# Four-head attention: pair sums joined on VectorE, one denominator product per query group, new step orders

## What was changed

A step `join g p` on VectorE adds the two pair sums of a group and a pair of heads; `fold g p` adds the 64 rows of the tail chunk onto the first 64 rows of that sum. One group of four products with ones (`den g 0`, one per head) then takes the place of three for each query group. SyncE waits once for each part of q and k instead of ahead of every copy. The step lists of the four-head stage have a new order on all engines: on TensorE the transposed scores of both groups now stand ahead of all `pv` and `den` steps, and the end is `proj 0, qkx 1, qka 1, qka 0, proj 1` where `qka 0` now reads x2, after `sum2 0`. The fillers change: five ahead of `max` steps instead of seven, and three new ones ahead of the first scores of the next layer.

```diff
--- before.py
+++ after.py
@@ -74,6 +74,7 @@
 PICKS = 6 * 1 + 1
 QUERIES = [(CHUNKS[of[0]][0], sum(CHUNKS[of[-1]]) - CHUNKS[of[0]][0]) for of in QUERY_CHUNKS]
 WIDEST = max(wide for _, wide in QUERIES)
+JOINED = (0, 1)
 
 RESIDUAL = [(0, 15), (15, H)]
 INPUT_ROWS = [[(0, PH)], [(0, 16), (16, PH)], [(0, PH)]]
@@ -90,7 +91,8 @@
 
 FILL = {"load": 8, "stats": 2, "hn": 11,
         ("row", 2, 0): 6, ("behind", 2, 0): 2,
-        ("max", 1, 1): 2, ("max", 0, 1): 2, ("max", 1, 2): 2, ("max", 0, 2): 1}
+        ("max", 1, 0): 1, ("max", 0, 0): 1, ("max", 0, 1): 1, ("max", 1, 1): 1, ("max", 0, 2): 1,
+        ("scores", 2, 0): 3}
 
 COLS = {}
 
@@ -127,32 +129,33 @@
 
 
 FOUR_PE = """
-q A, k B, vT C, max 0 0 A, max 1 0 B, max 1 1 C, max 0 1 D, max 1 2 A, max 0 2 B, sk 0 C, sq 0 D, max 1 3 A,
-row 0 0 B, max 2 0 C, max 2 1 D, max 2 2 A, st 0 0 2 B, max 3 0 C, st 0 0 0 D, max 3 2 B, st 0 0 1 A, max 3 1
-C, st 0 0 3 D, max 3 3 B, max 0 4 A, row 0 1 C, max 2 3 D, st 0 0 4 B, max 0 3 A, st 0 1 3 C, max 2 4 D, st 0
-1 2 B, max 3 4 A, st 0 1 1 C, max 1 4 D, st 0 1 0 B, st 0 1 4 A, row 1 1 C, pv 0 1 D, den 0 1, pv 0 2, den 0
-2, den 0 0, pv 0 3, pv 0 4, pv 0 0, st 1 1 1 A, row 1 0 C, st 1 1 3 B, st 1 1 0 D, proj 0 A, st 1 0 3 C, st 1
-1 2 B, st 1 0 2 D, st 1 0 0 A, st 1 0 1 C, qka 0 B, st 1 1 4 D, st 1 0 4 A, den 1 1 C, pv 1 2, den 1 0, den 1
-2, pv 1 1, pv 1 0, pv 1 4, pv 1 3, qkx 1 B, qka 1, proj 1 C
+q A, k B, vT C, max 1 2 A, max 1 0 B, max 0 0 C, max 0 1 D, max 1 1 A, max 0 2 B, sq 0 C, sk 0 D, max 1 3 A,
+max 1 4 B, row 0 0 C, max 2 0 D, max 2 2 A, st 0 0 1 C, max 2 1 B, st 0 0 0 D, max 3 1 A, st 0 0 2 C, max 3 0
+B, st 0 0 3 D, max 3 2 A, max 0 4 C, st 0 0 4 B, max 0 3 D, row 0 1 A, max 2 4 C, max 3 4 B, row 1 0 D, st 0 1
+0 A, st 0 1 1 C, max 2 3 D, st 1 0 1 B, st 0 1 3 A, st 0 1 2 C, max 3 3 B, st 1 0 4 A, st 1 0 0 D, row 1 1 B,
+st 1 0 3 C, st 1 0 2 A, st 1 1 2 B, st 1 1 4 D, st 1 1 0 C, st 0 1 4 A, st 1 1 3 B, st 1 1 1 D, pv 0 3 C, pv 1
+0 A, pv 0 4, pv 0 2, pv 0 0, den 0 0, pv 1 4, pv 0 1, den 1 0, pv 1 3, pv 1 1, pv 1 2, proj 0 C, qkx 1 B, qka
+1, qka 0 C, proj 1 A
 """
 
 
 FOUR_ACT = """
-q, k, vT, sk 0, sq 0, row 0 0, ex 0 0 2, ex 0 0 0, ex 0 0 1, ex 0 0 3, row 0 1, ex 0 0 4, ex 0 1 3, ex 0 1 2,
-ex 0 1 1, ex 0 1 0, row 1 1, ex 0 1 4, ex 1 1 1, row 1 0, ex 1 1 3, ex 1 1 0, ex 1 0 3, ex 1 1 2, ex 1 0 2, ex
-1 0 0, ex 1 0 1, qkh 0, ex 1 1 4, ex 1 0 4, qkh 1
+q, k, vT, sq 0, sk 0, row 0 0, ex 0 0 1, ex 0 0 0, ex 0 0 2, ex 0 0 3, ex 0 0 4, row 0 1, row 1 0, ex 0 1 0,
+ex 0 1 1, ex 1 0 1, ex 0 1 3, ex 0 1 2, ex 1 0 4, ex 1 0 0, row 1 1, ex 1 0 3, ex 1 0 2, ex 1 1 2, ex 1 1 4,
+ex 1 1 0, ex 0 1 4, ex 1 1 1, ex 1 1 3, qkh 1, qkh 0
 """
 
 
 FOUR_DVE = """
-low q, low k, max 0 0, max 1 0, max 1 1, max 0 1, max 1 2, max 0 2, max 1 3, max 2 0, max 2 1, max 2 2, max 3
-0, max 3 2, max 3 1, max 3 3, max 0 4, max 2 3, max 0 3, max 2 4, max 3 4, max 1 4, den 0, att 0, sum2 0, sum
-1 1 0, sum 1 1 1, sum 1 0 1, sum 1 0 0, stack 0, den 1, att 1, sum2 1, stack 1
+low q, low k, max 1 2, max 1 0, max 0 0, max 0 1, max 1 1, max 0 2, max 1 3, max 1 4, max 2 0, max 2 2, max 2
+1, max 3 1, max 3 0, max 3 2, max 0 4, max 0 3, max 2 4, max 3 4, join 0 0, fold 0 0, max 2 3, max 3 3, sum 1
+0 0, join 0 1, sum 1 0 1, fold 0 1, sum 1 1 1, sum 1 1 0, join 1 0, join 1 1, fold 1 0, fold 1 1, den 0, att
+0, den 1, att 1, sum2 0, stack 1, sum2 1, stack 0
 """
 
 
 FOUR_POOL = """
-sum 0 0 0, sum 0 0 1, sum 0 1 1, sum 0 1 0
+sum 0 0 0, sum 0 0 1, sum 0 1 0, sum 0 1 1
 """
 
 
@@ -463,6 +466,7 @@
         picks_zero, picks_ready = sem("picks_zero"), sem("picks_ready")
         hi_of = {n: sem(f"{n}_hi_ready") for n in ("q", "k")}
         stacked = {h: sem(f"stacked{h}") for h in MOVED}
+        joined, folded = ([[sem(f"{n}{g}{p}") for p in range(2)] for g in range(2)] for n in ("joined", "folded"))
         summed = [[[sem(f"summed{g}{t}{i}") for i in range(2)] for t in range(2)] for g in range(2)]
         hi_ready = {n: [sem(f"qk{n}{p}_hi_ready") for p in range(2)] for n in (2, 3)}
         stack_ready = {n: sem(f"qk{n}_stack_ready") for n in (2, 3)}
@@ -577,15 +581,16 @@
             for n in range(2):
                 sp.dma_start(conv_f[:, n], conv_w[n]).then_inc(conv_loaded[n], 16)
 
+            known = set()
             for h in MOVED:
-                for at, (q_part, k_part) in zip(STACK_AT, STACK_ROWS):
-                    first, second = PARTS_OF[q_part], PARTS_OF[k_part]
-                    sp.wait_ge(hi_of["q"], 1)
-                    sp.wait_ge(hi_of["k"], 1)
-                    if q_part == "q lo":
-                        wait_drained(sp, ("q",))
-                    if k_part == "k lo":
-                        wait_drained(sp, ("k",))
+                for at, of in zip(STACK_AT, STACK_ROWS):
+                    first, second = (PARTS_OF[part] for part in of)
+                    for part in of:
+                        if part not in known and part[2:] == "hi":
+                            sp.wait_ge(hi_of[part[0]], 1)
+                        elif part not in known:
+                            wait_drained(sp, (part[0],))
+                        known.add(part)
                     src = qk_parts[h * HD:(h + 1) * HD, first:second + 1:second - first, :]
                     sp.dma_start(stacks[at * HD:(at + 1) * HD, :, h, :].bitcast(F32), src.bitcast(F32))\
                         .then_inc(stacked[h], 16)
@@ -983,6 +988,26 @@
                 v.tensor_reduce(nrm[0:rows, h, c:c + 1], t.ap[0:rows, :, 0:NH], AX.XY, ALU.max, negate=True)\
                     .then_inc(t.drained, 1)
 
+            def join(g, p):
+
+                at, wide = QUERIES[g]
+                first, second = (pair_sums[:, i, 2 * p:2 * p + 2, at:at + wide] for i in range(2))
+                for i in range(2):
+                    dve.wait_ge(summed[g][p][i], 1)
+                v.tensor_tensor(second, first, second, ALU.add).then_inc(joined[g][p], 1)
+
+            def fold(g, p):
+
+                at, wide = QUERIES[g]
+                if g in JOINED:
+                    dve.wait_ge(joined[g][p], 1)
+                else:
+                    dve.wait_ge(summed[g][p][1], 1)
+                wait_drained(dve, ("st", g, p, NC - 1))
+                second = pair_sums[0:TAIL, 1, 2 * p:2 * p + 2, at:at + wide]
+                v.tensor_tensor(second, second, probs[0:TAIL, NC - 1, 2 * p:2 * p + 2, at:at + wide], ALU.add)\
+                    .then_inc(folded[g][p], 1)
+
             def denominators(g):
 
                 wide = QUERIES[g][1]
@@ -1134,7 +1159,8 @@
                                        ALU.mult, ALU.subtract).then_inc(t.drained, 1)
 
             for step in FOUR_DVE:
-                {"low": low, "max": top, "sum": lambda *of: add_pair(v, dve, *of), "den": denominators, "att": normalise,
+                {"low": low, "max": top, "sum": lambda *of: add_pair(v, dve, *of), "join": join,
+                 "fold": fold, "den": denominators, "att": normalise,
                  "sum2": project, "stack": lambda g: stack(2, g)}[step[0]](*step[1:])
             dve.wait_ge(pool_set, POOL_SET)
             for step in LATE_DVE:
@@ -1334,16 +1360,15 @@
 
                 at, wide = QUERIES[g]
                 t, first, last = begin_acc(("den", g, i))
-                if i < 2:
-                    for p in range(2):
-                        pe.wait_ge(summed[g][p][i], 1)
-                    part, rows = pair_sums[:, i, :, at:at + wide], 128
-                else:
-                    for p in range(2):
-                        wait_drained(pe, ("st", g, p, NC - 1))
-                    part, rows = probs[0:TAIL, NC - 1, :, at:at + wide], TAIL
+                slot = 1 if g in JOINED else i
+                for p in range(2):
+                    if slot:
+                        pe.wait_ge(folded[g][p], 1)
+                    else:
+                        pe.wait_ge(summed[g][p][0], 1)
+                part = pair_sums[:, slot, :, at:at + wide]
                 for h in range(HEADS):
-                    ins = mm(t.ap[h * HD:(h + 1) * HD, 1, 0:wide], ones[0:rows, 0:HD], part[:, h, :], start=first, stop=last)
+                    ins = mm(t.ap[h * HD:(h + 1) * HD, 1, 0:wide], ones[:, 0:HD], part[:, h, :], start=first, stop=last)
                 if last:
                     ins.then_inc(t.full, 1)
 
```

## What the kernel has to compute

```python
# L0: bilinear attention with 1x1 convolutions, added to x
# L1 (the layer of the change), per image, C = 128, N = 576, 4 heads, Ch = 32
h = group_norm(x.reshape(B, C, N), 8 groups) * w + b
q, k, v = (einsum('oc,bcn->bon', w_, h) + b_ for each of q, k, v)    # then split in 4 heads
attn = softmax(einsum('bhcn,bhcm->bhnm', q, k) / sqrt(Ch), axis=-1)
out = einsum('bhnm,bhcm->bhcn', attn, v)
x = x + einsum('oc,bcn->bon', p_w, out) + p_b
# L2: x = alpha * (one-head attention with 16 channels for q and k) + x
# L3: two 3x3 convolutions + BN + ReLU (one followed by position attention, one by channel
#     attention), concatenated, and a 3x3 convolution from 256 to 128 channels
```

## The kernel as it stood

| | us |
|---|---|
| median of 3 runs | 110.3 (109.89 to 111.55) |
| profiled execution, its own time | 110.18 |
| span of its slowest core | 108.3 |
| spans of the 8 cores | 106.5 to 108.3 |
| TensorE busy | 98.8 (91%) |
| VectorE busy | 64.3 (59%) |
| ScalarE busy | 55.1 (51%) |
| GpSimd busy | 58.2 (54%) |

### Profiler output for the unedited kernel

How to read it: one execution, slowest core, us unless ns; L and a number is a source line. 1 busy time by engine, 2 the same in 40 slices (tenths; PEclk the granted TensorE clock), 3 DMA queues, 4 the chain that set the end, 5 groups by cost and what they waited for, 6 DMA issues and landing times. The chain is left out here.

```text
span 108.3 us, 2002 instructions; the slowest of 8 cores (106.5 to 108.3 us)
## 1 busy us (share of the span) xinstructions
PE 98.8 (91%) x646; PEld 72.5 (67%) x646; DVE 64.3 (59%) x147; ACT 55.1 (51%) x128; POOL 58.2 (54%) x68
## 2 busy tenths in 40 slices
PE   6998999999899999998959899999889999999980
PEld 2686646647776522763743678997678968899970
DVE  4034552977899505476577219951785545967970
ACT  4046707504589920987279840234558685621310
POOL 8999227999439799019899999700000003404200
PEclk9999999999999999999999999999999999999999
DMA  3783900196894000000000000000000000000003
GB/s 64 160 329 84 362 5 0 37 217 158 161 196 167 0 6 0 0 3 6 0 3 0 0 0 6 0 0 0 0 0 0 0 6 0 0 3 0 0 0 109
DMA packets 2313, 5.64 MB, mean 52 GB/s; under 512 B 320, under 2 KB 1088, under 8 KB 2304
## 3 DMA queue, kind: packets, MB, share of 16 engines
q1 hardware_dynamic: 2160, 5.42, 18.0%
q10 hardware_dynamic: 144, 0.10, 0.5%
HBM read 3.90 MB, written 0.29 MB: 39 GB/s over the span
## 5 line engine op out<-in xcount | busy, mean ns | idle before, releaser
L538 POOL TENSOR_TENSOR probs<-late_pads 128x192 f32<-128x192 f32 (+2 forms) x6 | 4.2, 709 | 27.0 <-DVE late_pads L1067 22.4
L863 ACT ACTIVATE stacks<-probs 128x312 fp32r<-128x312 f32 (+2 forms) x12 | 4.5, 396 | 10.3 <-POOL probs L538 5.7
L564 POOL TENSOR_TENSOR pair_sums<-probs 128x768 f32<-128x768 f32 x4 | 7.3, 1835 | 3.7 <-ACT probs L787 3.7
L1155 PE MATMUL ps_A<-ones 128*128 128x512 bf16 x23 | 7.3, 467 | 1.1 <-DVE minus_half L902 1.1
L673 POOL TENSOR_TENSOR wino_l<-conv_f,wino_h 128x384 fp32r<-128x384 f32 x6 | 6.0, 998 | 0.6 <-issue 0.5
L1092 DVE TENSOR_TENSOR stacks<-probs,stacks 128x312 fp32r<-128x312 f32 (+2 forms) x12 | 5.3, 468 | 1.7 <-ACT stacks L863 1.5
L612 POOL MEMSET stacks<- 32x2304 f32 (+1 forms) x3 | 6.0, 2012 | 0.2
L663 POOL TENSOR_TENSOR wino_h<-late_pads,conv_f 128x384 fp32r<-128x384 f32 x6 | 6.0, 997 | 0.2
L664 POOL TENSOR_TENSOR late_pads<-late_pads,conv_f 128x384 f32<-128x384 f32 x6 | 6.0, 999 | 0.0
L1493 PE MATMUL ps_C<-stacks,wino_h 128*128 128x288 f32 x33 | 6.0, 305 | 0.0
L673 POOL TENSOR_TENSOR wino_l<-late_pads,wino_h 128x384 fp32r<-128x384 f32 x6 | 5.9, 998 | 0.0
(11 more groups left out here) (297 smaller groups left out, 278.1 us busy)
## 6 DMA issues: line engine op xcount, KB each, us to landing
conv_f<-conv_w SPq DMA_DIRECT2D x4, 576.0 KB, 5.8
stacks<-qk_parts SPq DMA_DIRECT2D x9, 144.0 KB, 2.9
wts<-weights SPq DMA_DIRECT2D x1, 909.0 KB, 5.2
wts<-weights SPq DMA_DIRECT2D x1, 209.0 KB, 5.2
probs<-x SPq DMA_DIRECT2D x1, 180.0 KB, 3.0
out<-probs SPq DMA_DIRECT2D x1, 156.0 KB, 2.0
out<-probs SPq DMA_DIRECT2D x1, 132.0 KB, 2.1
probs<-x SPq DMA_DIRECT2D x1, 108.0 KB, 3.0
```

What stands on the lines that cost most here:

```text
L564: engine.tensor_tensor(pair_sums[:, i, 2 * p:2 * p + 2, at:at + wide], first, second, ALU.add)\
L863: s.activation(input_rows(wino_in_h[n][i], n, part), input_rows(wino_in[n][:, i], n, part), ACT.Copy)\
L1155: return mm(ap, lhsT, rhs, start=True, stop=True)
```

## Measured

| | before | after |
|---|---|---|
| median | 110.17 us (109.71 to 111.55, 6 runs) | 117.25 us (116.27 to 117.53, 6 runs) |
| profiled execution, its own time | 110.18 us | 117.4 us |
| span of the slowest core | 108.3 us | 115.6 us |
| spans of the 8 cores | 106.5 to 108.3 us | 111.3 to 115.6 us |
| mean granted clock of the cores | 0.995 to 1.000 | 0.941 to 0.982 |

The account below looks back on a forecast made before the run. VectorE was expected to become the limit: half of TensorE's 2.0 us saving is lost in its queue, the next layer's scores start 1.0 us sooner, and everything behind moves along, giving 109.3 us, range 107.8 to 110.6 us.

Parts of the forecast that it names:

- The saving on TensorE: Four-head stage, TensorE: removing two of three denominator products per group, two wide and two narrow sets, saves 2.0 us.
- VectorE becomes the limit: Four-head stage: added joins and folds, all ahead of the first reciprocals, turn VectorE from slack into the limit.
- reaches the denominators at about 46.3 us: VectorE: tail of group 0 ready near 42 us, then one wide fold (1.0 us) and six narrow additions (3.3 us).
- a narrow addition at 0.55 us and a wide one at about 1.0 us: Prices of VectorE's added joins and folds: 0.55 us for 384 columns, about 1.0 us for 768.
- the last normalisation: After VectorE reaches the denominators, both denominators and normalisations take some 3.4 us, to 49.7 us.
- the next layer's scores: TensorE: 2.35 us after the last normalisation plus about 1.1 for the wide piece; start at about 53.2 us, 1.0 sooner.
- The fillers net out near zero: TensorE: the changed filler products add and remove about the same time, so near zero in the sum.
- The strongest way to the slower side: VectorE: fold or join waits for late exponential or GpSimd sum, delaying denominators 2.5 us: 111.8 us; over 2% slower 0.06.

## Afterwards

### Why the prediction was wrong

The main cause of the 6.1% is that VectorE's additions ran beside GpSimd's work. Both engines read two operands from SBUF in those instructions, and they held each other up. In the changed kernel a join or fold of 768 columns took 1.76 us beside GpSimd's work and 0.94 us without it, most of those of 384 columns 1.3 instead of about 0.5 us. From the second wide join to the first reciprocals VectorE needed 10.7 us instead of 5.4 us, and TensorE stood still for 3.9 us until the last fold. One added wait, which kept GpSimd idle until the four folds were done, brought the kernel from 117.25 to 110.86 us, beside 110.5 us for the kernel before; the same work was done on both engines. The second cause is thinner fillers on TensorE, 2.6 us.

- The saving on TensorE, two of three denominator products per group, about 2.0 us: borne out. The new order without the joins, three products per group, spans 110.3 to 111.0 us, against 108.3 to 108.9 us with the joins and a quiet GpSimd, both with the same early fall of the clock. The two kernels differ in GpSimd's wait as well, so this is near the size and no exact price.
- VectorE becomes the limit and reaches the denominators at about 46.3 us: right as to the engine, wrong as to the time. This is the step that failed, by the price of its terms. The forecast priced a narrow addition at 0.55 us and a wide one at about 1.0 us, both from the narrow sums of the kernel before. There GpSimd stood idle for 5.16 us, waiting for just these sums. The change gave VectorE eight more additions, most of them at a time when GpSimd had work of its own, and the forecast carried over a price measured alone; the denominators started at 53.24 us. With GpSimd held back and the old fillers they started at 45.80 us (forecast 46.3), the last normalisation ended at 49.16 us (49.7), and the next layer's scores started at 53.18 us (53.2). The last of these agrees by luck: the normalisation came 0.5 us sooner, and the way from it to the scores took 4.0 instead of 3.5 us. That kernel is 1.4% faster than before (ratio 0.9856, interval 0.9810 to 0.9902), 108.9 us, where 109.3 us was forecast. So the sum was nearly right for a kernel with no contention and the old fillers, and the kernel that was measured was not that one.
- The fillers net out near zero: wrong, and it is the second cause. Their number goes from seven to eight, 0.2 us each, and the forecast gave no term to what they do to the clock. With one filler ahead of each of five maxima instead of two ahead of three and one ahead of a fourth, TensorE of the changed kernel alternated single fillers with two products on 32 rows every 0.78 us, and on five of eight cores the granted clock then fell to 0.5, which is 1.2 GHz, from about 24 to 31 us. With the old amounts alone it stayed at 1.0 there, all cores spanned 111.8 to 112.8 us, and the time was 114.66 us, 2.6 us less. The trace has TensorE busy for 3.92 of the 4.00 us ahead of that fall, so busy time gave no warning.
- A clock effect behind a late denominator product was not in the sum at all. Behind the pause of 3.9 us TensorE ran at half clock: the two products of the wide projection took 1.65 instead of 0.83 us. With 18 filler products in the pause the clock stayed at full, cores without the early fall spanned 110.5 to 110.8 us where it had been 111.3 to 112.4 us, and the time fell by 1.0 us, to 116.23 us. The Trainium skill, page "TensorE: Matmul & The Clock Gate", section "What's actually happening", says that TensorE's clock is gated between 1.2 and 2.4 GHz by how busy it has been. The fall behind the pause agrees with that; the early fall came with TensorE recorded as busy, so the trace alone does not show why the thinner fillers bring it.
- The strongest way to the slower side was sought in additions that wait for late inputs, with 111.8 us. From the second wide join on the additions did not wait, they ran slow, and the pause and the thinner fillers each added their own loss of clock. The chance of a time over 2% slower was put at 0.06; it rested on one wait-based story and left out what the added instructions meet on the other engines.
- The two causes are nearly additive: 6.4 us for the quiet GpSimd and 2.6 us for the fillers alone, 8.4 us together. The test the other way round agrees: the kernel before, with GpSimd no longer made to wait for VectorE's four narrow sums, took 112.66 us instead of 110.73 us (ratio 1.0184, interval 1.0129 to 1.0239), and these sums took 4.19 us instead of 2.2 us.

What stays open: what SyncE's fewer waits are worth was not tried alone, nor how the 1.4% divides among the joins, the order, those waits and the three new fillers ahead of the next layer's scores. Why some cores kept the clock in the early part and others did not, in one and the same kernel, is not settled either.

### What to carry to other kernels

Before work is moved onto VectorE, look at what GpSimd does in that stretch: an addition with both inputs in SBUF has one price beside an idle GpSimd (0.94 us for 768 columns here) and nearly double that beside a busy one (1.76 us), and a wait that looks idle in the profile, like GpSimd's 5.16 us before, may be what keeps the price low. If the work must be there, hold the other engine back until it is done, where that engine has slack. And fillers are not priced by their length: taking two of seven away ahead of the maxima cost 2.6 us through the clock, so after any change of TensorE's rhythm read the granted clock of every core.

### What the runs showed of the hardware

- Additions on VectorE and GpSimd with their operands in SBUF slow each other down: 0.94 to 1.76 us for 768 columns and 0.55 to 1.3 us for 384 on VectorE, 1.0 to 1.3 us and, rougher, up to 2.65 us on GpSimd. Beside that 2.65 us instruction two narrow sums of VectorE kept 0.5 us each. Maxima of VectorE read from PSUM kept 0.74 and 0.76 us beside GpSimd's pair sum.
- In one execution of one kernel some cores kept TensorE's full clock and others fell to half: 105.6 to 105.8 us against 108.3 to 108.9 us, in the kernel with GpSimd held back and the thin fillers. With the fillers of before back in place, no core of the two traced executions (with and without the wait of GpSimd) did so.
- In the changed kernel this fall came although the records show TensorE busy throughout (3.92 of 4.00 us ahead of it at full clock, 4.00 of 4.00 us in the stretch that begins with it), with one filler of 512 columns and two products on 32 rows in turn.
